# Neighbourhood attention in front of a mixture of experts: values as the stationary operand in four column tiles, head sums from masked blocks of ones, and the heads added on GpSimd

### Which function is being tuned?

```python
qkv = (layernorm_c(x) @ qkv_w.T)             # q, k, v: 16 heads of 8
for a in range(7):
    for c in range(7):                       # window clipped at the borders
        logits.append(einsum("bhijd,bhijd->bhij", q * scale, k_at(a, c)) + rpb_at(a, c))
attn = softmax(logits)                       # over the 49 keys
out = sum(attn[..., t, None] * v_at(t))
x = x + out @ proj_w.T + proj_b
t = tokens(x)
p, i = top_k(softmax(ln(t) @ W_router), 2)   # normalised to sum 1
t = t + sum_e combine[:, e] * (relu(ln(t) @ W1[e] + b1[e]) @ W2[e] + b2[e])
```

### What was edited?

The operands of `weigh` are exchanged. For each of the unit's two tiles and each group of four heads (32 channels), the values (100 keys x 32 channels) are stationary, and the group's 64 weight columns (4 heads x 16 queries) stream; the result lies in one of four 32-partition column tiles. The sums come from 16 further matmuls per unit, in which a 100 x 32 block with ones in one head's 8 columns is stationary and 32 weight columns of that head (two tiles x 16 queries) stream. So a unit has 8 + 16 fp32 matmuls in place of 4. VectorE takes one reciprocal of 128 x 32 and one product of 128 x 128. GpSimd multiplies with a 0/1 mask that keeps each channel's own head and adds the four heads in two steps, directly into the operand of the projection. TensorE's `fold_heads`, ScalarE's eviction of its result and the split into two halves go away. The window rows of the values lose their column of ones (129 to 128 words).

```diff
+L_T, L_V, L_P = 3, 4, 5
-L_T, L_V, L_P, L_H, L_F = 3, 4, 5, 6, 7
-VW = 2 * 64 + 1
+VW = C
...
-ps_val = [bank[i][:, 0:4 * AVW].rearrange("p (a k) -> p a k", a=4)[:, :, 0:64] for i in (4, 5)]
-ps_sum = [bank[i][:, 64:64 + 2 * 2 * AVW].rearrange("p (t c) -> p t c", t=2)[:, :, 0:2] for i in (4, 5)]
-ps_own = [bank[i][:, 320:352].rearrange("p (k h) -> p k h", k=4) for i in (4, 5)]
+ps_val = [bank[i][:, 0:2 * GH * NQ] for i in (4, 5)]
+ps_sum = [bank[i][:, 2 * GH * NQ:2 * GH * NQ + 2 * NQ] for i in (4, 5)]
...
+    pe.wait_ge(s["f_done"], UPP * J + UNITS * (st + 1))
+    if not (isinstance(J, int) and J == 0 and st == 0):
+        pe.wait_ge(s["proj_out"], 2 * J + st)
+    if st == 0 and not early(J, 2):
+        pe.wait_ge(s["r_cap"], J)
+    pe.matmul(ps_o.rearrange("p (r t c) -> p r t c", r=TS, c=TS), proj_w_sb[:],
+              osb[:, st].rearrange("p t (r c) -> p r t c", c=TS), start=True, stop=True)\
...
@@ TensorE, weigh
-        for blk in range(2):
-            at = (2 * t + blk) * AVW - blk
-            mm = pe.matmul(bank[4 + m % 2][:, at:at + 65], pt[:, m % 2, 2 * t + blk, :],
-                           vwin[:, st, 2 * u + t, 64 * blk:64 * blk + 65], start=True, stop=True)
+        for g in range(4):
+            mm = pe.matmul(o[32 * g:32 * g + 32, t * 64:t * 64 + 64], vwin[:, st, 2 * u + t, 32 * g:32 * g + 32],
+                           keys[:, t, 64 * g:64 * g + 64], start=True, stop=True)
+    for h in range(GH):
+        for g in range(4):
+            own_ = 64 * g + NQ * h
+            mm = pe.matmul(o[32 * g:32 * g + 32, 128:160].rearrange("p (t q) -> p t q", t=2), sel[:, h, :],
+                           keys[:, :, own_:own_ + NQ], start=h == 0, stop=h == GH - 1)
     mm.then_inc(s["av_done"], 1)
-
-def fold_heads(J, st):
-
-    pe.wait_ge(s["oml_done"], UPP * J + UNITS * (st + 1))
-    if not (isinstance(J, int) and J == 0 and st == 0):
-        pe.wait_ge(s["proj_out"], 2 * J + st)
-    if st == 0 and not early(J, 2):
-        pe.wait_ge(s["r_cap"], J)
-    for t in range(NTILE):
-        for n, part in enumerate((om_h, oml)):
-            mm = pe.matmul(ps_o[:, t * NQ:(t + 1) * NQ],
-                           part[:, st, t // 2, 2 * (t % 2):2 * (t % 2) + 2, :].rearrange("p b c -> p (b c)"),
-                           fold_b[:], start=n == 0, stop=n == 1)
-    mm.then_inc(s["o_done"], 1)
...
@@ VectorE
+    v.memset(sel[:], 0.0).then_inc(s["ones_set"], 1)
+    v.wait_ge(s["ones_set"], 1)
+    for h in range(GH):
+        v.memset(sel[:, h, HD * h:HD * h + HD], 1.0).then_inc(s["ones_set"], 1)
...
-        v.wait_ge(s["orec_done"], n)
-    v.reciprocal(rec[:].rearrange("p (t b) -> p t b", t=2), ps_sum[m % 2]).then_inc(s["rec_done"], 1)
-
-def own_head(J, m, par):
-    n = UPP * J + m
-    v.wait_ge(s["rec_done"], n + 1)
-    if not (isinstance(n, int) and n < 1):
         v.wait_ge(s["om_done"], n)
-    v.tensor_tensor(orec[:], ps_own[m % 2], rec[:].unsqueeze(2).to_broadcast([128, 4, 8]), ALU.mult)\
-        .then_inc(s["orec_done"], 1)
-
-def pick(J, m, par):
+    v.reciprocal(rec[:], ps_sum[m % 2]).then_inc(s["rec_done"], 1)
+
+def divide(J, m, par):
 
     n = UPP * J + m
     st, u = divmod(m, UNITS)
-    v.wait_ge(s["orec_done"], n + 1)
-    if u == 0 and not (isinstance(J, int) and J == 0):
-        v.wait_ge(s["o_done"], 2 * J + st - 1)
-    v.tensor_tensor(om[:, st, u].rearrange("p a (h d) -> p a h d", d=HD),
-                    ps_val[m % 2].rearrange("p a (h d) -> p a h d", d=HD),
-                    orec[:].unsqueeze(3).to_broadcast([128, 4, 8, HD]), ALU.mult).then_inc(s["om_done"], 1)
+    v.wait_ge(s["rec_done"], n + 1)
+    if reached(J, m, RING):
+        v.wait_ge(s["f_mask"], n - RING + 1)
+    v.tensor_tensor(on[:, ring(m, par)], ps_val[m % 2].rearrange("p (t h q) -> p t h q", t=2, h=GH),
+                    rec[:].rearrange("p (t q) -> p t q", t=2).unsqueeze(2).to_broadcast([128, 2, GH, NQ]),
+                    ALU.mult).then_inc(s["om_done"], 1)
...
@@ GpSimd
-def split_l(J, m, par):
+def fold_heads(J, m, par):
     n = UPP * J + m
     st, u = divmod(m, UNITS)
     g.wait_ge(s["om_done"], n + 1)
-    g.tensor_tensor(oml[:, st, u], om[:, st, u], om_h[:, st, u], ALU.subtract).then_inc(s["oml_done"], 1)
+    g.tensor_tensor(msk[:], on[:, ring(m, par)], own.unsqueeze(1).unsqueeze(3).to_broadcast([128, 2, GH, NQ]),
+                    ALU.mult).then_inc(s["f_mask"], 1)
+    g.wait_ge(s["f_mask"], n + 1)
+    g.tensor_tensor(hlf[:], msk[:, :, 0:2], msk[:, :, 2:4], ALU.add).then_inc(s["f_half"], 1)
+    if u == 0 and not (isinstance(J, int) and J == 0):
+        g.wait_ge(s["proj_done"], 2 * J + st - 1)
+    g.wait_ge(s["f_half"], n + 1)
+    g.tensor_tensor(osb[:, st, 2 * u:2 * u + 2], hlf[:, :, 0], hlf[:, :, 1], ALU.add).then_inc(s["f_done"], 1)
...
@@ ScalarE
+    a.activation(vrow[:].rearrange("p n c -> p (n c)"), ps_a[0:HALF, :], ACT.Copy).then_inc(s["v_out"], 1)
...
-def o_evict(J, st):
-    a.wait_ge(s["o_done"], 2 * J + st + 1)
-    if not (isinstance(J, int) and J == 0):
-        a.wait_ge(s["proj_done"], 2 * J + st - 1)
-    a.activation(osb[:, st].rearrange("p (r t c) -> p r t c", r=TS, c=TS),
-                 ps_o.rearrange("p (t r c) -> p r t c", t=NTILE, r=TS), ACT.Copy)\
-        .then_inc(s["o_out"], 1)
...
```

More of the change, by code:

```diff
@@ L58 @@
 MASKED = -1.0e30
-TURN = 128 + NQ + 8 + 128
+GH = 4
+TURN = 128 + GH + 128
 GRUN = (GW - 1) * PADW + GW
@@ L82 @@
 WIN_DMAS = 16 * (KW + 2)
-AVW = 66
 def build(nc, x, qkv_w_t, rpb, proj_w_t, proj_b, w_router, w1, b1, w2, b2, cst, win, cst2, out):
@@ L117, in build @@
         ident = cst_sb[:, 0:128]
-        fold = cst_sb[:, 128:128 + NQ]
-        own = cst_sb[:, 128 + NQ:128 + NQ + 8]
-        avg = cst_sb[:, 128 + NQ + 8:TURN]
+        own = cst_sb[:, 128:128 + GH]
+        avg = cst_sb[:, 128 + GH:TURN]
         proj_w_sb = sb("proj_w_sb", [C, C])
@@ L174, in build @@
         pt = asb("pt", [NKEY, 2, 4, 128])
[L175 to L180, removed]
+        sel = asb("sel", [NKEY, GH, 32])
+        rec = asb("rec", [128, 2 * NQ])
+        on = asb("on", [128, RING, 2, GH, NQ])
+        msk = asb("msk", [128, 2, GH, NQ])
+        hlf = asb("hlf", [128, 2, 2, NQ])
+        osb = asb("osb", [C, 2, NTILE, NQ])
         powc = asb("powc", [HALF, QT])
@@ L213, in build @@
         rowsb = rows[:].bitcast(BF16)
-        om_h = om[:].bitcast(BF16)[:, :, :, :, 1::2]
         rowsi = rows[:].bitcast(I32)
@@ L227, in build @@
         names = """w_in w_scaled w1_in cst_in rpb_in pad_out gath_in turned win_in bias_done zeroed pad_zero
-            x_in mean_done xc_done sq_done sub_done th_done oml_done
+            x_in mean_done xc_done sq_done sub_done th_done
             var_done ve_done root_done spread_done xn_done q_done q_h q_out k_done k_h k_out v_done v_out v_store q_exp0 q_exp1
-            v_in0 v_in1 s_done max_done exp_done t_done av_done rec_done orec_done om_done
-            o_done o_out proj_done proj_out bias_out near_in0 near_in1 xres_in0 xres_in1 x1_store0 x1_store1
+            v_in0 v_in1 s_done max_done exp_done t_done av_done ones_set rec_done om_done
+            split_w f_mask f_half f_done proj_done proj_out bias_out near_in0 near_in1 xres_in0 xres_in1 x1_store0 x1_store1
             c_small r_small r_wrm r_const r_first r_x0 r_x1 r_t r_turned r_logit r_stat r_ve r_pow r_nmr r_lg r_top r_atf r_hot r_hots
@@ L268, in reached @@
                 return m >= d or not (isinstance(J, int) and J == 0)
-            FOLD, EVICT, PROJECT = UNITS - 1 + L_F, UNITS + L_F, UNITS + L_F + 1
+            PROJECT = UNITS + L_P + 2
             def strip_ends(J, m, par, d):
@@ L390, in body @@
                     windows(J, 1, tail and J == PAIRS - 1)
+                    load_res(J, 0)
                     if more:
@@ L394, in body @@
                         store_x1(J - 1, 1)
-                    load_res(J, 0)
                     if more:
@@ L437, in _ @@
                 pe.wait_ge(s["zeroed"], 2)
+                pe.wait_ge(s["ones_set"], 5)
                 pe.wait_ge(s["c_small"], 32)
@@ L491, in proj @@
                 def proj(J, st):
-                    pe.wait_ge(s["o_out"], 2 * J + st + 1)
-                    pe.matmul(ps_o, proj_w_sb[:], osb[:, st], start=True, stop=True)\
+                    pe.wait_ge(s["f_done"], UPP * J + UNITS * (st + 1))
[5 more added lines that the diff above has]
+                              osb[:, st].rearrange("p t (r c) -> p r t c", c=TS), start=True, stop=True)\
                         .then_inc(s["proj_done"], 1)
@@ L532, in weigh @@
                         pe.wait_ge(s["om_done"], n - 1)
+                    keys = pt[:, m % 2].rearrange("k (t b) q -> k t (b q)", t=2)
+                    o = bank[4 + m % 2]
                     for t in range(2):
-                        for blk in range(2):
-                            at = (2 * t + blk) * AVW - blk
-                            mm = pe.matmul(bank[4 + m % 2][:, at:at + 65], pt[:, m % 2, 2 * t + blk, :],
```

(67 more changed lines are left out.)

### Where does the old version spend its time?

How to read it: one execution, slowest core, us unless ns; L and a number is a source line. 1 busy time by engine, 2 the same in 40 slices (tenths; PEclk the granted TensorE clock), 3 DMA queues, 4 the chain that set the end, 5 groups by cost and what they waited for, 6 DMA issues and landing times. The chain is left out here.

```text
span 2887.1 us, 100193 instructions
## 1 busy us (share of the span) xinstructions
PE 2611.9 (90%) x31450; PEld 2177.2 (75%) x31451; DVE 2207.1 (76%) x11775; ACT 2095.4 (73%) x5724; POOL 1583.7 (55%) x2025
## 2 busy tenths in 40 slices
PE   3789999999999999999999999999939999999733
PEld 2578888888888888888888888888826666677522
DVE  2458888888888888888888888888758888888656
ACT  0358888888888888888888888888837777777500
POOL 2025555555555555555555555556657777777700
PEclk9689999999999999999999999999969999999955
DMA  2476665666666566666656656666475445445398
GB/s 46 105 138 127 130 133 128 134 131 133 132 134 132 130 131 130 130 131 134 132 128 128 129 128 129 133 130 128 108 134 124 116 117 118 114 118 114 91 277 243
DMA packets 713929, 377.36 MB, mean 131 GB/s; under 512 B 422528, under 2 KB 669984, under 8 KB 713504
## 3 DMA queue, kind: packets, MB, share of 16 engines
q1 hardware_dynamic: 660704, 235.97, 44.0%
q10 hardware_dynamic: 24192, 81.67, 8.6%
q0 software_dynamic: 28608, 54.48, 6.3%
HBM read 233.43 MB, written 98.11 MB: 115 GB/s over the span
## 5 line engine op out<-in xcount | busy, mean ns | idle before, releaser
L1060 ACT ACTIVATE pr<-sc,nmx 128x100 f32<-128x100 f32 x3136 | 921.6, 370 | 49.7 <-DVE nmx L681 49.0
L961 POOL TENSOR_TENSOR oml<-om 128x256 f16<-128x256 f32 x784 | 479.9, 612 | 768.2 <-DVE om L709 759.5
L536 PE MATMUL bank<-vwin,pt 100*128 100x65 f32 x6272 | 802.3, 271 | 6.5 <-issue 6.2
L536 PEld LDWEIGHTS bank<-vwin,pt 100*128 100x128 f32 x6272 | 770.5, 194 | 11.6 <-issue 6.8
L681 DVE CUSTOM_DVE_ANT_0 sc<-bank,near 128x100 f32<-128x100 f32 x3136 | 633.6, 257 | 182.9 <-PE bank L513 165.1
L1068 ACT ACTIVATE pt<-bank 100x512 f32<-100x512 f32 x784 | 460.8, 588 | 177.1 <-PE bank L522 168.1
L1404 ACT ACTIVATE work<-bank,b_sb 128x512 f32<-128x512 f32 (+1 forms) x735 | 436.7, 700 | 167.5 <-PE bank L1280 165.7
L1386 POOL DMA_INDIRECT yrows<-ye,meta x420 | 449.7, 1071 | 154.6 <-issue 109.8
L522 PE MATMUL bank<-cst_sb,pr 128*100 128x128 f32 x3136 | 509.9, 286 | 0.0
L929 POOL DMA_INDIRECT xrows<-rows,idx x448 | 433.9, 969 | 114.8 <-issue 74.5
L513 PE MATMUL bank<-kimg,held 64*128 64x100 bf16 (+1 forms) x9408 | 382.6, 214 | 56.8 <-DVE nmx L681 53.6
(11 more groups left out here) (132 smaller groups left out, 2990.8 us busy)
## 6 DMA issues: line engine op xcount, KB each, us to landing
vwin<-v_pix SPq DMA_DIRECT2D x1120, 60.5 KB
near<-bias_rows ACTq DMA_DIRECT2D x112, 600.0 KB, 4.8
work<-yrows SPq DMA_DIRECT2D x112, 224.0 KB, 3.9
held<-qring SPq DMA_DIRECT2D x896, 14.0 KB
v_pix<-vrow SPq DMA_DIRECT2D x56, 225.8 KB
xin<-in_x SPq DMA_DIRECT2D x56, 224.0 KB
xres<-in_x SPq DMA_DIRECT2D x112, 112.0 KB
x<-xres SPq DMA_DIRECT2D x112, 112.0 KB
```

The source lines that it names most:

```text
L536: mm = pe.matmul(bank[4 + m % 2][:, at:at + 65], pt[:, m % 2, 2 * t + blk, :], vwin[:, st, 2 * u + t, 64 * blk:64 * blk + 65], start=True, ...
L961: g.tensor_tensor(oml[:, st, u], om[:, st, u], om_h[:, st, u], ALU.subtract).then_inc(s["oml_done"], 1)
L1060: i = a.activation(pr[:, r, k, :], sc[:, r, k, :], ACT.Exp, bias=nmx[:, r, k:k + 1], scale=-1.0)
```

### How long did it take before?

| | |
|---|---|
| measured, median of 3 | 2884.0 us (2880.19 to 2891.1) |
| the profiled execution | 2888.97 us, span 2887.1 us |
| TensorE matmul, weight load busy | 90%, 75% of the span |
| VectorE, ScalarE, GpSimd busy | 76%, 73%, 55% |
| mean granted TensorE clock | 0.95 |
| TensorE matmul instructions | 31450 |

### What was predicted before the run?

TensorE was taken to bound the kernel: `weigh` 0.64 us more a unit, the fold 0.23 us less, net 0.41 us times 784 units, about 320 us more. Expected 3200 us, between 2740 and 3550.

### What happened to the run time?

Run time went up by 0.72%.

The changed kernel takes 2913.2 us (median of 20 runs), the kernel before 2887.8 us (20 runs beside them): a ratio of 1.0072, with a 95% interval of 1.0048 to 1.0096. It is a little slower, by far less than the 320 us that were forecast. The profiled execution has a span of 2897.6 us, and TensorE has 59570 matmul records in place of 31450.

A forecast was written before the change was run, and what follows sets the result against it.

The forecast's parts named there:

- TensorE sets the pace: In the attention: TensorE's matmuls busy 1981 of 2070 us, VectorE and ScalarE near 81%, GpSimd at 57%.
- The price of a matmul record in a column tile: In `weigh`: 27 to 35 ns a record, 48 records taken as 1.48 us, so 0.64 us more a unit.
- The upper bound of the prediction: In `weigh`: without any overlap between column tiles, 1.9 us a unit and about 3530 us for the run.
- The fold on TensorE: On TensorE: the fold's weight loads go, saving 178 us over the run, 0.23 us a unit.
- GpSimd: Behind `weigh`: three dependent operations, no more than the old 0.61 us plus two hand-overs, staying under the unit's length.
- The rival that was named: In `weigh`: four column tiles run concurrently, 48 records take 0.6 us, about 2620 us; chance of 0.25 for faster.

The follow-up runs named there:

- own heads first: Changed kernel with one block of ones per column tile summing all four heads, own heads picked from values and sums together: 2739.5 us, 0.9487 to the kernel before.

### Why was the prediction wrong?

The forecast was 3200 us, 320 us slower, because TensorE sets the pace of the attention and would have more to do. The change is 0.7% slower (2913.2 for 2887.8 us), and for another reason: TensorE has less to do, and loses what that gains, and a little more, because its code is loaded too slowly and its clock falls behind the stops: at least 2.1 us of the 35.9 us that a pair of strips takes. That 2913 us lies between the stated 2740 and 3550 us is luck: matmuls far cheaper than forecast were offset by a cost that was not in the sum.

- **That TensorE sets the pace** was right. With GpSimd's three steps cut to one the time did not move (2910.9 us); with a second round of sums on TensorE it rose to 3575 us.
- **The price of a matmul record in a column tile** is the step that failed. The prediction took 27 to 35 ns from the scores' closely packed records, which load 128 columns and stream 100, and so 1.48 us for the 48 records of a unit, which load 32 and stream 32 or 64. The trace after shows 15 ns for a value record and 13 ns for a sum record, 0.65 us in all, less than the 0.84 us of the old form. So `weigh` gives 0.19 us a unit where 0.64 us more was forecast. Going round the tiles explains only a part: with the same matmuls ordered tile by tile, a sum record took 25 ns, a value record still 15 ns, and `weigh` 1.05 us. The upper bound of the prediction, 1.9 us without any overlap, was far off for that order; in proportion to the 105 ns for 128 columns from which it was estimated it would have been 1.7 us.
- **The fold on TensorE** was counted at 0.23 us a unit, from the busy time of its weight loads, which overlap. From its start to the next group's it took 0.78 us a strip, 0.11 us a unit, so its going was worth half of what was counted.
- **What was not in the sum at all on TensorE**: groups beside the column tiles became longer. The transposes took 0.57 us to the next start for 0.48 us, the projection 0.58 for 0.49 us. Over all groups that became longer this is some 2 us a pair of strips, by the medians to the next start at full clock, and takes back half of what `weigh` (2.6 us) and the fold (1.6 us) gave. Laying out the projection's operand without strides left it at 0.58 us; the cause is open.
- **GpSimd** was put at its old 0.61 us and two hand-overs, and under the unit's length. It took 0.97 us a unit of some 2.5 us, so the conclusion held.
- **The rival that was named**, the column tiles at once with 0.6 us for a unit's 48 records and 2620 us, had the price nearly right (0.65 us) and the wrong end. It took the fold at twice its worth, left out the longer groups beside the tiles, and did not ask how fast TensorE's instructions come. They arrive in code packets of 256 instructions; the page after shows 434 of them for 214. The shortest pair of strips needs one every 4.4 us; where TensorE was made to ask for more, by doing the sums twice, they came every 4.2 us in the median (4.35 us in the mean) and no faster.

The account, by pairs of strips: before, 35.2 us. A least-squares fit of 48 pairs' lengths in the trace after to their waits for other engines, their stops (idle time of TensorE that no wait explains) and their time at 1.2 GHz puts a pair without the last two at 33.8 us (33.0 us plus the waits), the stops at 1.3 us and the low clock at 0.8 us (0.38 us for each of 2.1 us): 35.9 us. So by the fit TensorE's lighter work gave 1.4 us a pair, and 2.1 us went back. An estimate from three kernels with hardly any stops (fewer and wider sums; own heads first; the same instructions tile by tile) gives more: their pairs less their waits and the difference in the length of their sums leave 32.0 to 32.3 us, with the change's 1.0 us of waits 33.0 to 33.3 us, so that 2.6 to 2.9 us a pair went back. What the stops and the low clock do not hold of that is not located. The net loss of 0.7 us a pair is some 35 us over the 50-odd pairs of the steady part, and the first projection begins 23 us sooner (122 for 145 us; moving one line at VectorE's start in the kernel before brought 3 to 5 us of these, and the rest is open). The spans differ by 10.5 us.

That the loading of code cost the gain is shown by four runs. A third fewer records, with more columns to stream, had no stops and no low clock and took 2859 us. Twice the sums raised the stops from 60 to 333 us. The same instructions in a slower order had 5 us of stops. And with 24 records a unit in place of 48, and no part left out, the kernel took 2739.5 us, 5.1% under the one before. In the trace after, 18 of the 19 stretches at 1.2 GHz between 250 and 2050 us come close behind a stop; ahead of the other one (1297.7 us) the trace shows no idle time. But the clock is not bound to the code: with only a quarter of the sums the stops went, 112 us of waits for VectorE and ScalarE took their place, and 130 us still ran at 1.2 GHz. Nor does all idle time lower it: with own heads first 72 us of waits came with only 7 us at 1.2 GHz.

The Trainium skill describes this loading in "Runtime: NRT & Kernel Launch", section "Instruction fetch mechanics": blocks of 16 KiB, 256 instructions, streamed through a queue of the sequencer's own. The trace agrees (16384 bytes a packet, a mean of 256 instructions between packets). The page adds that crossing a block is "mostly hidden"; here it is so at 9.6 us a packet in the kernel before, and not at 4.6 us in the one after.

### What carries over to other kernels?

Where a matmul is broken into many small ones, count instructions beside columns: at a pace that asks for 256 of TensorE's instructions (weight loads count) every 4.4 us this kernel's engine ran dry, and at 5.0 us hardly (5 us of stops). Take the price of a small record from a row of the same form, or give both prices their chance; a start-to-start pace in the timeline is safer than busy time, which overlaps. An arrangement that is neutral can hide a good one: column tiles with a quarter of the sums' records gave 5%, by letting VectorE and GpSimd pick the heads from values and sums alike.

### What did the runs show of the hardware that was not expected?

- fp32 matmuls of 100 x 32 stationary and 32 or 64 streamed columns went at 13 and 15 ns a record going round four column tiles. The 32-column ones went at 25 ns when 8 in a row fell into one tile and added into one place there; the 64-column ones stayed at 15 ns with 4 in a row in one tile. The Trainium skill, "TensorE: Matmul & The Clock Gate", section "Back-to-back issue gap", gives a floor of about 25 ns for 1 to 64 columns: the 8 in a row agree with it, and all the others go below it.
- Code packets of 16 KB followed one another at no less than 3.3 us in any of these runs, at 4.35 us in the mean where most were asked for, and fewer packets on the other queues (520617 for 714154) did not bring them sooner.
- Full-width fp32 groups next to those in column tiles took 0.05 to 0.14 us longer to the next start: the transposes 0.09, the projection 0.09, the four matmuls that spread the norm 0.14 us (0.93 to 1.08 us). The bf16 scores, which use half of the rows, stayed at 0.42 us. Why was not tried beyond the operand's layout.
